# Attention kernel: the softmax normalization of a pair of heads is emitted one query block later

**Trace summary.** The page is one execution under the profiler, slowest core; times in us unless marked ns, Lnnn a source line. Parts: engine busy times, 40 slices in busy tenths (PEclk is TensorE's granted clock), DMA queues, the critical chain, the costliest instruction groups (busy, mean ns, idle before and its releaser), DMA issues.

```text
span 4737.8 us, 59833 instructions; the slowest of 8 cores (4686.8 to 4737.8 us)
## 1 busy us (share of the span) xinstructions
PE 3667.6 (77%) x18461; PEld 1365.5 (29%) x18816; DVE 1799.7 (38%) x4041; ACT 2440.0 (52%) x2433; POOL 69.1 (1%) x134
## 2 busy tenths in 40 slices
PE   3788888866678888885658888888666888888757
PEld 1333333212233333321223333332122333333212
DVE  4333333364533333336433223223645222222453
ACT  0477777610057877750004777776100677787500
POOL 0000000000000000000000000000000000000000
PEclk8899999968899999986778899999689998999978
DMA  4000000010100000010130000000101000000101
GB/s 104 10 16 17 12 12 5 7 23 1 32 12 17 14 12 12 10 25 9 67 98 7 17 17 14 12 5 8 22 1 32 14 17 12 12 12 10 25 18 54
DMA packets 33075, 97.75 MB, mean 21 GB/s; under 512 B 5384, under 2 KB 5512, under 8 KB 31232
## 3 DMA queue, kind: packets, MB, share of 16 engines
q0 software_dynamic: 17600, 44.13, 6.0%
q1 hardware_dynamic: 15168, 49.79, 3.1%
HBM read 120.99 MB, written 17.02 MB: 29 GB/s over the span
## 4 chain that ended last, share of the span: by engine, by line
PE 55%; ACT 19%; DVE 9%; issue 8%; DVEq 6%; DMA 1%; ACTq 0%; SPq 0%
ACT s_pbuf L573 19%; PE psC L581 9%; PE psC L588 6%; DVEq L157 5%; PE psA L561 5%; PE psD L427 4%; PE psA L814 4%; PE psE L427 4%; PE psB L561 4%; PE psD L360 3%; PE psE L360 3%; PE psE L528 2%; PE psD L528 2%; DVE s_xnT L365 2%; PE psE L463 2%
## 5 line engine op out<-in xcount | busy, mean ns | idle before, releaser
L573 ACT ACTIVATE s_pbuf<-psA,s_negbb 128x1024 bf16<-128x1024 f32 x1024 | 1141.0, 1114 | 711.0 <-PE psA L567 679.5
L573 ACT ACTIVATE s_pbuf<-psB,s_negbb 128x1024 bf16<-128x1024 f32 x1024 | 1140.0, 1113 | 235.7 <-PE psB L567 205.7
L581 PE MATMUL psC<-s_pbuf,s_vaug 128*128 128x512 bf16 x1831 | 710.9, 388 | 329.7 <-ACT s_pbuf L573 285.9
L588 PE MATMUL psC<-s_pbuf,s_vaug 128*128 128x512 bf16 x2017 | 781.6, 387 | 97.3 <-ACT s_pbuf L573 65.2
L581 PEld LDWEIGHTS psC<-s_pbuf,s_vaug 128*128 128x128 bf16 x2048 | 195.9, 96 | 928.6 <-issue 928.6
L360 PE MATMUL psD<-s_bigi,s_xns 128*128 128x512 bf16 x498 | 160.5, 452 | 375.6 <-DVE s_xns L351 375.5
L775 ACT ACTIVATE s_expw<-s_logb,s_negm 128x8 f32<-128x8 f32 x64 | 19.2, 301 | 804.8 <-DVE s_negm L772 804.8
L561 PE MATMUL psA<-s_qt,s_kt 64*128 64x512 bf16 x1024 | 404.8, 395 | 0.4
L567 PE MATMUL psA<-s_qt,s_kt 64*128 64x512 bf16 x1024 | 404.9, 395 | 0.0
L561 PE MATMUL psB<-s_qt,s_kt 64*128 64x512 bf16 x1024 | 404.3, 395 | 0.1
L567 PE MATMUL psB<-s_qt,s_kt 64*128 64x512 bf16 x1024 | 404.3, 395 | 0.0
(11 more groups left out here) (136 smaller groups left out, 3636.5 us busy)
## 6 DMA issues: line engine op xcount, KB each, us to landing
s_xbuf<-x SPq DMA_DIRECT2D x32, 512.0 KB, 18.2
y<-s_xbuf SPq DMA_DIRECT2D x32, 512.0 KB, 2.7
s_rexp<-hbm_rr SPq DMA_DIRECT2D x56, 256.0 KB, 3.5
s_wpool<-base POOLq DMA_DIRECT2D x8, 1024.0 KB, 13.4
s_wpool<-wo_a POOLq DMA_DIRECT2D x2, 2048.0 KB, 19.2
s_wpool<-wq_a POOLq DMA_DIRECT2D x16, 256.0 KB, 3.7
s_wpool<-wk_a POOLq DMA_DIRECT2D x16, 256.0 KB, 3.7
s_wpool<-wv_a POOLq DMA_DIRECT2D x16, 256.0 KB, 3.7
```

The costliest lines, as they stand in the source:

```text
L573: P.op("scalar", lambda q, ps=ps, kpar=kpar, hg=hg: q.activation(pbuf[:, kpar * 1024:(kpar + 1) * 1024], ps[:, 0:1024], AF.Exp, bias=negbb ...
L581: P.op("tensor", lambda q, kt=kt, kpar=kpar, par=par: q.matmul(psC[0:128, 0:512], vaug[:, par * NT * 192 + kt * 192:par * NT * 192 + kt * ...
L588: P.op("tensor", lambda q, kt=kt, kpar=kpar, par=par: q.matmul(psC[0:128, 512:1024], vaug[:, par * NT * 192 + kt * 192 + 64:par * NT * 192 ...
```

**Starting point.**

- Time, median of 2 runs: 4720.22 us (4705.94 to 4734.49)
- Profiled execution, its own time: 4739.41 us
- Its span, slowest core: 4737.8 us
- Spans of the 8 cores: 4686.8 to 4737.8 us
- TensorE busy: 3667.6 us (77%)
- ScalarE busy: 2440.0 us (52%)
- VectorE busy: 1799.7 us (38%)
- Chain of work that ended last: TensorE 55%, ScalarE 19%, VectorE 9%, issue 8%

**Task.**

```python
x = x + attn_a(layernorm(x))      # x: 16 x 2048 x 1024, 16 heads of 64
x = x + ffn(layernorm(x))         # 1024 -> 1024 base, plus 8 low-rank experts, top 2 by router
x = x + attn_b(layernorm(x))
x = x + ffn(layernorm(x))

# attention
attn = softmax(q @ k.T / sqrt(64)) * head_mask      # head_mask in attn_a only
out  = (attn @ v) @ Wo + bo
```

**Modification.** The multiply of pair hg-1 is emitted before block 2 of pair hg, not before block 1. In the last pair, the two reads that bring the first half of its reciprocals into `rexp` are emitted after block 2, not after block 1. Nothing is added or left out.

```diff
             for qg in range(NQG):
-                if qg == 1:
+                if qg == 2:
                     for m in mid:
                         m()
...
                     d("sync", "rrout", hrr[slot][1:2, hh * 1024:(hh + 1) * 1024],
                       rrow[0:1, 0:1024],
                       reads=["rrow"], writes=[f"hrr{slot}"], tag=f"{tag}.rro1.{hg}.{hh}")
-                    if hg == 7 and qg == 1:
-                        d("sync", "rrin", rexp[0:64, 0:1024],
-                          hrr[slot][0:1, 0:1024].to_broadcast([64, 1024]),
-                          reads=[f"hrr{slot}"], writes=["rexpb"], tag=f"{tag}.rri0h.{hg}")
-                        d("sync", "rrin", rexp[64:128, 0:1024],
-                          hrr[slot][1:2, 0:1024].to_broadcast([64, 1024]),
-                          reads=[f"hrr{slot}"], writes=["rexpb"], tag=f"{tag}.rri1h.{hg}")
+                if hg == 7 and qg == 2:
+                    slot = hg % 2
+                    d("sync", "rrin", rexp[0:64, 0:1024],
+                      hrr[slot][0:1, 0:1024].to_broadcast([64, 1024]),
+                      reads=[f"hrr{slot}"], writes=["rexpb"], tag=f"{tag}.rri0h.{hg}")
+                    d("sync", "rrin", rexp[64:128, 0:1024],
+                      hrr[slot][1:2, 0:1024].to_broadcast([64, 1024]),
+                      reads=[f"hrr{slot}"], writes=["rexpb"], tag=f"{tag}.rri1h.{hg}")
```

**Estimate beforehand.** The loop between TensorE and ScalarE was taken to bound the attention stages. Last pairs (1.2 us back, 1.2 us taken, 4 stages), the other 24 places and the later reads each came to 0: 4719 us, between 4698 and 4745.

**Outcome.** The kernel needs nearly the same time, 0.29% less.

The changed kernel took 4689.57 us (median of 43 runs), the kernel before, run beside it, 4702.98 us (median of 42). The ratio is 0.9971 with a 95% interval of 0.9959 to 0.9984, that is 14 us faster (0.29%), with 8 to 19 us as the interval. Ratios, here and in the experiments, leave out the executions in which the cores of one die were clearly slower at a lower granted clock; the plain medians hold them, and can stand differently.

What follows compares the result with a forecast made beforehand.

Steps and rivals of the forecast that it cites:

- the sum of 0, with 5 us at most either way: Last pair of heads in 4 attention stages: about 1.2 us given back, 1.2 us taken, 0 net, 5 us at most.
- the other 24 places: Moved multiplies outside the last pairs of heads: TensorE waits for VectorE next to nothing, so the sum is 0 again.
- the last pair gives back 1.2 us at one boundary and takes it at the next: Last pair, 4 stages: TensorE's wait of 1.6 us shrinks by about 1.2 us; the next boundary's 0.7 us grows by 1.2 us.
- The multiply never waited for its broadcast: At the old block boundary the multiply starts without waiting for the broadcast reciprocals, so it gains nothing from the delay.
- The later half-row reads: Last pair's half row of reciprocals, fetched a block later: lands in about 3 us, wanted 25 us on, costs 0.
- the change stays far within 2%: Whole kernel: chance 0.97 of a time within 2%, 0.01 of faster and 0.02 of slower by over 2%.

**Why the prediction of no gain was wrong.**

**Main cause.** The kernel became 0.29% faster (ratio 0.9971, 0.9959 to 0.9984), in the main because the 1.17 us multiply no longer stands in VectorE's queue in front of an eviction that TensorE waits for: about 10 of the 14 us are found in the attention stages, where it did. With the multiply left in its old block and only emitted behind those evictions, the ratio was 0.996 (0.9945 to 0.9975); with it in the new block but emitted four fillers earlier, in front of an eviction, 1.0049 (1.0034 to 1.0064). Which block it is in does not matter, and with the 28 multiplies left out altogether the blocks of the fourth attention stage that had become shorter were no shorter still than with them behind the eviction (23.07 and 27.02 us).

**The forecast was 4719 us, between 4698 and 4745; it became 4690.** Of these 29 us, 17 are not the change: the forecast started from 4720 us, the median of 2 runs of the kernel before, and the median of 42 is 4703 us. But the sum of 0, with 5 us at most either way, was wrong too, in two steps and with two omissions.

**Wrong: "in the other 24 places TensorE waits for VectorE next to nothing".** That was read from one stretch of 120 us in the first attention stage and taken for all four. It held for the 18 of the first three stages: there too an eviction came right behind the multiply, but in none of the 8 cores did TensorE wait for it. In the fourth stage (second sequence, layer b), each of pairs 1 to 6 made TensorE wait 0.8 us for the `psE` eviction behind the multiply, and block 1 was 0.9 us longer for it (23.99 us against 23.07 us). This stage has no bias and no running maxima, so other fillers, and another eviction, meet the block boundary. Six pairs make 5.5 us, and the last pair's block 1 another 1.13 us; the whole stage went from 739.4 us to 733.0 us.

**Wrong: the last pair gives back 1.2 us at one boundary and takes it at the next.** The gain came: its block 1 fell by 1.13 us in stages 2, 3 and 4, and by 3.0 us in stage 1. The loss did not: block 2 stayed at 28.27 us in the fourth stage. At the old place the multiply went directly behind the transposes and in front of two evictions. At the new one the fillers emitted at the boundary contain the awaited eviction, which is thus ahead of it, and the multiply falls mostly into time in which VectorE had nothing to do. Timeline of VectorE after the change, core 4:

```profile
4356.16 0.64 DVE L543 TENSOR_TENSOR s_xbuf<-s_xbuf,psD 128x512 f32<-128x512 f32 x1
4356.73 1.20 DVE L681 TENSOR_TENSOR s_aoT<-s_aoT,s_rexp 128x2048 bf16<-128x2048 bf16 x1
4358.09 0.69 DVE L543 TENSOR_TENSOR s_xbuf<-s_xbuf,psE 128x512 f32<-128x512 f32 x1 [0.16 <-PE psD L528]
```

The Trainium skill, PSUM — Partial Sum Buffer, section "Engine vs sequencer instructions", says that VectorE's queue is strictly first in, first out. The trace agrees: in the old place, in pair 4 of the fourth stage, the eviction of `psE` began at 4059.50 us, right behind the multiply that began at 4058.40 us, although its last matmul was done at 4055.6 us.

**Left out: where the new place costs.** In the second stage the multiply now stands in front of two evictions in block 2, and where the clock was full that block went from 22.34 to 23.40 us (pair 3). Waits of TensorE in block 2 of pair 3 after the change, core 4:

```profile
PE psD L463 <- DVE s_vaug L481: 1.0, 1, 1.0
```

In many of these blocks the granted clock fell for a moment, before the change too, and there the difference was smaller: mostly 23.3 to 23.9 us before and 23.4 to 23.9 us after. Over pairs 1 to 7 the sum of block 2 rose from 169.9 to 172.0 us in the mean of the cores, 2.1 us. This takes back over a third of what pairs 1 to 6 gain in the fourth stage. With only their multiplies moved, the kernel took 1.0003 of the time before (0.9973 to 1.0033), and with only the last pair changed 0.9979 (0.9957 to 1.0001); neither can be told from no effect by its time alone.

**Left out: the clock's part.** In the last pair of the first stage, block 1 fell by 3.0 us, where the wait alone is worth 1.5 us: 29.04 us became 27.56 us on cores at full clock. Before, TensorE stood idle for 2.2 us there, and then in all 8 cores the granted clock fell to half for 3.4 us. Windows of core 0 (PE busy, ..., granted clock) around it, and the whole block:

```profile
877.00:879.00 2.00, 0.00 (x0) 0.00 (x0) 2.00 (x4) 0.57 (x1) 0.00 (x0) 1.00 0.00 0
879.00:881.00 2.00, 1.97 (x6) 0.45 (x7) 0.49 (x1) 0.00 (x0) 0.00 (x0) 0.51 0.00 0
881.00:883.00 2.00, 2.00 (x9) 0.62 (x7) 0.00 (x0) 1.11 (x1) 0.00 (x0) 0.64 0.00 0
...
872.44:903.06 30.62, 27.33 (x119) 8.84 (x118) 11.26 (x21) 18.15 (x17) 0.00 (x0) 0.94 0.00 1
```

After the change, same block and core, with a wait of 1.1 us:

```profile
873.41:900.97 27.56, 25.40 (x118) 8.45 (x117) 10.12 (x20) 17.81 (x17) 0.00 (x0) 1.00 0.00 1
```

**Right.** The multiply never waited for its broadcast, so the delay itself could bring nothing: the old block with another place in the queue brought the gain. The later half-row reads brought nothing that can be seen; with them moved alone the kernel took 0.9995 of the time before (0.9975 to 1.0014). And the change stays far within 2%.

**The sum.** Fourth stage 6.4 us, last pair of the first stage 3.0 us, of the second 1.1 us, third stage 1.3 us (block 1 of the last pair 1.13 us shorter, three blocks 2 changed by -0.37, -0.18 and +0.36 us), less 2.1 us in the second: 9.7 us of a measured 14 (8 to 19). The stretch between the first attention stage's last block and the next stage's first went from 406.1 to 402.2 us (median of the cores), at a granted clock of 0.797 and 0.807; no instruction of it was changed. These 3.9 us would fill the sum, but what set that clock wasn't isolated. The four other kernels that took the multiply away from in front of the awaited eviction in the last pair had 400.3 to 403.3 us there; of the two that did not, the one with only the reads moved had 403.4 us and the one with pairs 1 to 6 moved 405.7 us. So about 4 of the 14 us stay open.

**What to carry to other kernels.**

When an operation off the critical path is moved within an engine's queue, look at its neighbours in the queue, not at the engine's share or at the distance in time: what stands directly behind it, and who waits for that. Read this at every kind of place where it occurs, since the same code in another stage can meet other work; here one stage of four held 6.4 of the 14 us. An eviction right behind the operation is not enough to make it costly: in 18 of the 28 places before the change there was one, and TensorE did not wait for it. A long operation goes behind the evictions that free an accumulator, and into a time when the engine is idle anyway.

**What was not expected of the hardware.**

TensorE's granted clock, at its two levels of 2.4 and 1.2 GHz, fell here after short waits in a busy stretch. Block 1 of the last pair in the first stage, shown above, has a wait of 2.2 us in three kernels: the one before, the one with only the reads moved and the one with only pairs 1 to 6 moved. The clock fell within 0.4 us of the wait's end in 8, 7 and 4 of their 8 cores. In the five kernels in which the wait was 1.1 us, it fell in none of 40 cores. It is not the length alone. In the same block of the third stage the wait was 2.2 us too, and the clock fell in 2, 6 and 6 of 8 cores. In block 2 of pair 4 in the fourth stage TensorE waits 1.2 us for an exponential, and before the change the clock stayed full; with the multiply ahead of the fillers a second wait of 1.2 us came 1.6 us behind it, and the clock fell in 5 of 8 cores (26.8 us against 25.57 us).

A fall in the first of these blocks cost 1.6 us on top of the wait (30.6 us against 29.04 us, in the kernel with only pairs 1 to 6 moved). The Trainium skill, TensorE: Matmul & The Clock Gate, section "A second HAM failure mode: psum-queue depth-cycling", tells of a related case: a kernel in which TensorE was briefly idle between groups of matmuls so often that the clock swung between its two levels. The falls here came after one or two waits. So a wait that grows by about a microsecond can cost more than its length: in the kernel with the multiply ahead of the fillers the third stage lost 18.9 us for 7.9 us of added waits.
